# Cross-attention and MoE layer on one core: every K and V projection one slot later

### Which function is being tuned?

```python
# x: 4 x 128 x 512, context: 4 x 2048 x 512, 16 heads of 32, all f32
x = x + cross_attention(layernorm(x), ctx)   # softmax over axis=1 of [n, query, head, key]: over the heads' queries
x = x + local_attention(layernorm(x))        # groups of 128, two halves of 64
x = x + moe(layernorm(x))                    # 8 experts, top 1, 512 -> 1024 -> 512

# the part that the change touches
q = (queries @ Wq + bq).reshape(N, L, H, D)
k = (keys @ Wk + bk).reshape(N, S, H, D)
v = (values @ Wv + bv).reshape(N, S, H, D)
sm = jnp.einsum('nlhd,nshd->nlhs', q, k) / math.sqrt(D)
sm = jax.nn.softmax(sm, axis=1)
attn = jnp.einsum('nlhs,nshd->nlhd', sm, v).reshape(N, L, H * D)
return attn @ Wo + bo
```

### What was edited?

K of block b is projected beside tile 2b-1, the one just ahead of the block, and V of block b beside tile 2b, its first. Before, K was projected beside tile 2b-2 and V beside tile 2b-1. The splits of the context into high and low parts move by one slot as well, from behind even tiles to behind odd ones. The last V projection of a sequence now falls in the second slot of the next one (or of the tail), and V of the very first block falls into the slot of the first tile. Every other instruction stays.

```diff
--- before.py
+++ after.py
@@ -373,12 +373,10 @@
                     in1=rz[:, t % 2, :].unsqueeze(2).to_broadcast([P, H, DH]), op=ALU.mult).then_inc(vs_ready, 1)
 
             def batch(n, first):
-                if first < 0:
-                    split_low(n, 0)
                 for t in range(first, AFTER):
                     scale_v(n, t)
-                    if t % 2 == 0 and t // 2 + 2 < BLK:
-                        split_low(n, t // 2 + 2)
+                    if t % 2 and (t + 3) // 2 < BLK:
+                        split_low(n, (t + 3) // 2)
 
                     if first < 0 and t in (AT_WO // 2 - 1, AT_X2_IN // 2 - 1):
                         inverse_root(2 * n + NB - 2 + (t > 0))
@@ -480,12 +478,10 @@
                 nc.scalar.activation(xn_t[:, :, :], ps_m4, ACT.Copy).then_inc(tr_ready, 1)
 
             def batch(n, first):
-                if first < 0:
-                    split_high(n, 0)
                 for t in range(first, AFTER):
                     exps(n, t)
-                    if t % 2 == 0 and t // 2 + 2 < BLK:
-                        split_high(n, t // 2 + 2)
+                    if t % 2 and (t + 3) // 2 < BLK:
+                        split_high(n, (t + 3) // 2)
                     if first < 0 and t == AT_SUM // 2 - 1:
                         local_exp(n - 1)
                 if first < 0:
@@ -711,7 +707,7 @@
 
             def batch(n, first):
                 for t in range(first, AFTER):
-                    b = t // 2 + 1
+                    b = (t + 1) // 2
                     maxima(n, t)
                     if t or first:
                         sums(n, t - 1)
@@ -722,7 +718,7 @@
                         prepare(2 * t)
                     if first < 0:
                         local(n - 1, 2 * t)
-                    if t % 2 == 0:
+                    if t % 2:
                         take_k(n, b)
                     else:
                         take_v(n, 2 * b)
@@ -747,8 +743,6 @@
             take_k(0, 0)
             take_q(0)
             queries(0)
-            take_v(0, 0)
-            take_v(0, 1)
             batch(0, 0)
             start = own[1]
             with dve.Fori(1, NB) as n:
@@ -760,6 +754,8 @@
                 maxima(NB - 1, t)
                 sums(NB - 1, t - 1)
                 if t == AFTER:
+                    take_k(NB - 1, BLK - 1)
+                if t == AFTER + 1:
                     take_v(NB - 1, T - 2)
                     take_v(NB - 1, T - 1)
             sums(NB - 1, T - 1)
@@ -1083,13 +1079,13 @@
 
             def batch(n, first):
                 for t in range(first, AFTER):
-                    b = t // 2 + 1
+                    b = (t + 1) // 2
                     scores(n, t)
                     if first < 0:
                         local(n - 1, 2 * t)
                     else:
                         prepare(2 * t)
-                    project_v(n, b) if t % 2 else project_k(n, b)
+                    project_k(n, b) if t % 2 else project_v(n, b)
                     if t or first:
                         weigh(n, t - 1)
                     if first < 0:
@@ -1100,13 +1096,14 @@
             transpose_xn(0)
             project_k(0, 0)
             make_q(0)
-            project_v(0, 0)
             batch(0, 0)
             with pe.Fori(1, NB) as n:
                 batch(n, FIRST)
             for t in range(AFTER, T):
                 scores(NB - 1, t)
                 if t == AFTER:
+                    project_k(NB - 1, BLK - 1)
+                if t == AFTER + 1:
                     project_v(NB - 1, BLK - 1)
                 weigh(NB - 1, t - 1)
             weigh(NB - 1, T - 1)
```

### What does the profiler show before the change?

The page is one execution under the profiler, slowest core; times in us unless marked ns, Lnnn a source line. Parts: engine busy times, 40 slices in busy tenths (PEclk is TensorE's granted clock), DMA queues, the critical chain, the costliest instruction groups (busy, mean ns, idle before and its releaser), DMA issues.

```text
span 874.7 us, 20654 instructions
## 1 busy us (share of the span) xinstructions
PE 775.6 (89%) x7936; PEld 638.3 (73%) x7936; DVE 439.6 (50%) x861; ACT 408.3 (47%) x2102; POOL 176.3 (20%) x141
## 2 busy tenths in 40 slices
PE   5999999999999899999989999999657419999992
PEld 4888888887888788778978887889525217777760
DVE  6556645564766546467554645856422731212121
ACT  1555768763776575557756835867520100000000
POOL 5122234221222232112222302232110020000002
PEclk9999999999999999999998999999858658999997
DMA  8163200100100201001020000011055129999603
GB/s 285 54 223 112 90 26 26 51 25 7 44 26 27 52 28 47 2 25 51 26 51 27 26 25 26 26 49 27 1 187 222 24 71 331 344 342 345 238 12 108
DMA packets 40014, 81.06 MB, mean 93 GB/s; under 512 B 12528, under 2 KB 12528, under 8 KB 39920
## 3 DMA queue, kind: packets, MB, share of 16 engines
q1 hardware_dynamic: 38320, 74.52, 24.8%
q0 software_dynamic: 1600, 5.24, 1.7%
HBM read 70.58 MB, written 9.18 MB: 91 GB/s over the span
## 4 chain that ended last, share of the span: by engine, by line
PE 73%; DVE 6%; ACT 3%; issue 2%; DMA 2%; POOL 1%; POOLq 0%; DVEq 0%; ACTq 0%
PE ps_proj L950 18%; PE ps_proj L964 15%; PE ps_s L1152 8%; PE ps_pv L1163 7%; PE ps_s L978 7%; PE ps_pv L992 6%; PE ps_m L1028 4%; ACT e_sb L453 3%; PE ps_m L1011 2%; PE ps_m L1034 2%; PE ps_m L1043 1%; DVE kd L638 1%; DVE z L665 1%; PE ps_m L1017 1%; PE ps_m L1052 1%
## 5 line engine op out<-in xcount | busy, mean ns | idle before, releaser
L453 ACT ACTIVATE e_sb<-ps_s,nmax 128x128 f32<-128x128 f32 x1024 | 358.4, 402 | 209.8 <-DVE nmax L593 209.8
L453 ACT ACTIVATION_READ_ACCUMULATOR e_sb<-ps_s,nmax 128x1 f32 x1024 | 247.8, 242 | 0.0
L593 DVE TENSOR_REDUCE nmax<-ps_s 128x4 f32<-128x512 f32 x256 | 159.1, 685 | 64.8 <-PE ps_s L978 64.6
L370 POOL TENSOR_TENSOR v_scaled<-v_raw,rz 128x512 f32<-128x512 f32 x64 | 68.0, 1062 | 458.0 <-DVE rz L598 307.4
L950 PE MATMUL ps_proj<-ctx_hi,wk_hi 128*128 128x256 f32 x512 | 149.5, 292 | 3.6 <-POOL ctx_lo L361 3.5
L950 PE MATMUL ps_proj<-ctx_lo,wk_hi 128*128 128x256 f32 x512 | 145.5, 284 | 0.0
L950 PE MATMUL ps_proj<-ctx_hi,wk_lo 128*128 128x256 f32 x512 | 145.4, 284 | 0.0
L964 PE MATMUL ps_proj<-wv_hi,ctx_hi 128*128 128x512 f32 x256 | 106.9, 418 | 0.0
L950 PEld LDWEIGHTS ps_proj<-ctx_hi,wk_hi 128*128 128x128 f32 x512 | 98.8, 193 | 7.2 <-POOL ctx_lo L361 3.9
L964 PE MATMUL ps_proj<-wv_lo,ctx_hi 128*128 128x512 f32 x256 | 100.7, 393 | 0.0
L964 PE MATMUL ps_proj<-wv_hi,ctx_lo 128*128 128x512 f32 x256 | 100.5, 393 | 0.0
(11 more groups left out here) (146 smaller groups left out, 763.1 us busy)
## 6 DMA issues: line engine op xcount, KB each, us to landing
w<-in_w SPq DMA_DIRECT2D x18, 2048.0 KB, 9.1
ctx_raw<-in_ctx_t SPq DMA_DIRECT2D x32, 512.0 KB, 3.3
wqkv<-in_wqkv_t SPq DMA_DIRECT2D x1, 3072.0 KB, 15.0
slots_x<-s SPq DMA_DIRECT2D x11, 256.0 KB, 4.3
b<-in_b SPq DMA_DIRECT2D x9, 256.0 KB, 10.4
xs<-slots_x SPq DMA_DIRECT2D x9, 256.0 KB, 8.2
slots_y<-y POOLq DMA_DIRECT2D x9, 256.0 KB, 6.9
wkv_raw<-in_wk SPq DMA_DIRECT2D x1, 1024.0 KB, 5.7
```

What stands on the lines that cost most here:

```text
L370: nc.gpsimd.tensor_tensor(out=v_scaled[:, t % 2, :].rearrange("p (h d) -> p h d", d=DH), in0=v_raw[:, t % 4, :].rearrange("p (h d) -> p h ...
L453: last = nc.scalar.activation(e_sb[:, t % 2, h * L:(h + 1) * L], ps_s[k][:, g, :], ACT.Exp, bias=nmax[:, t % 2, h:h + 1], scale=1.0, accum ...
L593: nc.vector.tensor_reduce(nmax[:, t % 2, :].rearrange("p (g k) -> p k g", k=G)[:, k, :], ps_s[k][:, :, :], AX, ALU.max, negate=True).then_ ...
```

### How fast was the old version?

| | before |
|---|---|
| median of 3 runs | 874.06 us (873.91 to 879.03) |
| profiled execution: its time, its span | 876.33 us, 874.7 us |
| TensorE busy, 60 to 600 us | 20.00 of 20, 39.43, 39.98, 40.00 of 40, 96.02, 95.91, 95.55, 97.76 of 100 us |
| TensorE busy, 600 to 640 us | 29.16 of 40 us, granted clock 0.87 |
| VectorE's waits, 60 to 600 us, for the K projection (kt, L578) | 64.3 us in 46 waits, longest 2.2 |
| VectorE's waits, 60 to 600 us, for the V projection (v_raw, L587) | 49.8 us in 30 waits, longest 2.1 |

### What was expected?

TensorE was taken to set the pace, busy about 97% from 60 to 600 us. The terms summed as 874.1 - 3.6 + 0.4 = 870.9 us; the forecast was 870.8 us, range 867.5 to 875.0.

### Did it help?

Run time went up by 1.4%.

| | before | after |
|---|---|---|
| median | 875.72 us (873.91 to 879.03, 4 runs) | 888.16 us (887.12 to 889.18, 4 runs) |
| ratio, 95% interval | | 1.0138 (1.0100 to 1.0175) |
| profiled span, granted clock | 874.7 us, 0.944 | 886.5 us, 0.933 |

A forecast was written before the change was run, and what follows sets the result against it.

The forecast's parts named there:

- First scores 3.6 us earlier: At the kernel's start, first scores go at 24.7 us, 3.6 us earlier, with the value projection under the first exponentials.
- The end costs between 0 and 1 us: At the kernel's end, filling the last slot but one with a projection costs between 0 and 1 us.
- From a K projection to the scores of its block, 0 to 1 us over the loop: In the loop, scores opening a block follow the K projection with only the weighing between: 0 to 1 us.
- The sum: Whole kernel: 874.1 us, less 3.6 at the start, plus 0.4, gives 870.9 us.
- the rest of the loop as a shift without cost: Main stretch: projections move one slot later against the tiles, no work added or removed; effects only at ends and K hand-overs.
- The prediction's way to a slower end: Loop: about 30 hand-overs each expose 0.3 us of kt's addition and semaphore, 9 us in all, giving 879.5 us.

### Why was the prediction wrong?

The main cause is a collision of two instructions on engines that were both off the critical path. The change moves the splits of the context into high and low parts along with the projections. GpSimd's split of the last block, 2.38 us, thereby comes to stand beside a layer norm of VectorE at the end of each of the three later sequences. The norm's subtraction, which began 0.07 us behind the split, took 2.59 us instead of 0.49, and TensorE, which used to find the norm's result ready by 0.1 us, waited 2.24 us for it, three times. With that one split put ahead of the norm again and all else of the change kept, the kernel took 877.19 us instead of 888.16; with such an instruction added to the kernel before, and nothing moved, it took 884.31 us instead of 874.86. In the three places the kernel lost 14.2 us; 9.4 of these came back with the split, and 4.8 stayed.

- **First scores 3.6 us earlier: right.** The value projection of the first block no longer stands ahead of them. The profile shows 2.99 us; the two variants of the changed kernel that were run show 3.54 (split put ahead) and 3.32 (wait filled).
- **The end costs between 0 and 1 us: right without the collision.** The last slot but one, filled with a projection, took 7.86 us for 8.77. The last four tiles as a whole took 4.1 us more, because a collision falls among them; with that split put ahead again they took 0.7 us more.
- **From a K projection to the scores of its block, 0 to 1 us over the loop: right.** From tile 0 to tile 12 of the last sequence the kernel took 118.61 us after and 118.92 before, and waits for K's addition did not appear. The sum took 0.4 us for this term and the end together, though their ranges of 0 to 1 us each centre on 1.0; at 0.6 us that does not matter here.
- **The step that failed: the sum had no term for the moved splits.** The prediction looked at how long VectorE waits for projections, concluded that it is on time, and took the rest of the loop as a shift without cost. That average says nothing of the slot in which VectorE's result is only just on time. The norm's result came at 296.42 us and TensorE came for it at 296.55, a slack of 0.1 us, so the 2.1 us of the collision went straight into the path. The prediction's way to a slower end, late VectorE work around the norm, named the right neighbourhood but the wrong instruction: it expected the bias addition of K to be exposed some 30 times.
- **The price of a wait: the clock comes on top.** The waits are 3 x 2.24 = 6.7 us, and moving the split ahead gave back 9.4 us in the three places, so a wait cost about 1.4 times its length (an estimate from these two). The added instruction alone brought 5.9 us of waits and cost 9.1 us there. With the wait filled by matmuls of no use, the last sequence took 2.8 us less and its granted clock stayed at 1.00, where with the change it fell to 0.50. At the turn of the loop, TensorE's further idle time of some 3 us brought the clock to 1.2 GHz anyway, and only 0.5 to 0.6 us were saved. Over the whole kernel the same 7,936 matmuls kept TensorE busy for 785.1 us instead of 775.6, so its idle time grew by only 2.3 of the 11.8 us of span.
- **What is left, and stays open: 4.8 us.** Without the collision the kernel is still at 1.002 of before (1.0003 to 1.0038), although it starts about 3 us ahead. The two turns of the loop take 2.8 and 1.3 us more than before, the last tiles 0.7. The prediction had no term for these turns either. Three things differ there in the trace. The first slot of the next sequence now holds the K projection, 48 matmuls where V has 24. The scores of that slot run as 27 matmuls, a gap of about 1 us, and 5 more, where before they ran as 32. And the clock is low for longer, with no wait for xn ahead: in the second sequence for some 10 us, where before it was for under 4, and in the last one, from 616.5 to 619.9 us, where before it was at 1.00 in this very stretch, behind almost the same matmuls and the same gap of 0.69 us. Which of them costs how much wasn't tried, nor whether the new order or chance brings the clock down: the kernel before itself took 23.03 us over one turn and 24.25 over the other. A loss of 1.96 us in one slot of the third sequence, at a granted clock of 0.58 that before was 1.00, came with the change and with the wait filled, and is absent with the split put ahead and with the added instruction alone; its cause is open too.

Why the two instructions would collide is told by the Trainium skill, in "SBUF — State Buffer", section "Who interferes with whom": VectorE and GpSimd share a pair of ports into SBUF; `tensor_scalar` can enter the modes that take it, and whoever issues first keeps it for the whole instruction while the other fully blocks. The trace agrees, though it doesn't show the ports themselves: the subtraction, a `tensor_scalar`, ended 0.28 us behind the split when it had begun 0.07 us behind the split's start, and 0.29 us behind it in the kernel before, where it had begun 1.56 us behind the start. So it finished by the split's end and not by its own length of 0.49 us. The maxima, reductions out of PSUM, were not touched: with the split beside them (285.45 to 287.83 us, the maxima from 286.46, in the kernel with the split put ahead) they took 2.49 us as ever.

### What carries over to other kernels?

When a schedule is shifted, list what every engine runs beside what, in the new places, and look above all at short chains that end exactly when the bottleneck engine comes for them; an average of waits doesn't show them. Keep a GpSimd pass over SBUF away from a chain of VectorE that TensorE is about to wait for: here moving one such instruction by one place in its queue was worth 11 us, while the same collision in places with slack, of which the kernel before has several, brought no wait. Price a new wait of TensorE above its length, since the clock can come on top: here 6.7 us of waits cost 9.4.

### What did the runs show of the hardware?

- A VectorE subtraction of 128x512 in f32 took 0.49 us alone and 2.58 to 2.60 us when it began just behind a GpSimd subtraction of 128x1024 with two SBUF inputs, which itself was no slower (2.38 to 2.40 us); begun 1.56 us behind its start, it took 1.13 us. A VectorE addition of 128x512 with two SBUF inputs (`s<-s,nm`) took 2.62 us for 0.69. Four reductions of 128x512 out of PSUM took 2.49 us with or without it.
- The granted clock fell to 1.2 GHz after stretches in which TensorE was busy for 0.60 and 0.66 of 2 us each, and stayed there for over 10 us although TensorE was almost fully busy from 305 us on (2.00 of 2.00 us in each stretch from 305.03 to 311.03, the granted clock 0.50, 0.50 and 0.61).
- With the split put ahead, the granted clock was 0.50 from 616.5 to 619.9 us, behind a gap of TensorE of only 0.69 us; before the change a gap of the same 0.69 us at this place was followed by 1.00.
- At the turn of the loop TensorE stood for 3.37 us before the change and 2.40 us after it in which the profile shows no one it waits for.
